# A Perceiver block on one core: the first output projection in two halves, and self attention's products in a new order

### What does this kernel compute?

```python
x = x + _L0_xattn_ref(ctx_1024, _layernorm(x, axis=-1), mask_BxS2_bk0, ...)   # ends with out @ Wout
x = x + _L0_attn_ref(_layernorm(x, axis=-1), W_Q, W_K, W_V, W_O, ...)
x = x + _L0_ffn_ref(_layernorm(x, axis=-1), w_gate, W1, b1, W2, b2)

def _cos_attention(y, W_Q, W_K, W_V, W_O):       # inside _L0_attn_ref, y is a layer norm of x
    q = jnp.einsum('btd,idh->btih', y, W_Q)      # one number for a head and token
    k = jnp.einsum('btd,idh->btih', y, W_K)
    V = jnp.einsum('btd,idh->btih', y, W_V)
    q = jnp.tanh(q) * (PI / 4)
    k = jnp.tanh(k) * (PI / 4)
    cos_k, sin_k = (jnp.cos(k), jnp.sin(k))
    cos_KV = jnp.cumsum(cos_k * V, axis=1)
    sin_KV = jnp.cumsum(sin_k * V, axis=1)
    cos_Q, sin_Q = (jnp.cos(q), jnp.sin(q))
    heads = cos_Q * cos_KV + sin_Q * sin_KV
    cos_K, sin_K = jnp.cumsum(cos_k, axis=1), jnp.cumsum(sin_k, axis=1)
    denom = cos_Q * cos_K + sin_Q * sin_K + COS_EPS
    return jnp.einsum('dhi,btih->btd', W_O, heads / denom)
```

### Which lines change?

All products stay. On TensorE, the first token tile's output projection is split by head pairs: four ahead of the last step's turned probabilities, four behind the last attended step. The first turn_z of self attention moves from the end of both branches to behind the join. The queries and keys are made tile by tile, the first tile's ahead of the second tile's turn. Key sums, turned keys and turned queries move ahead of one, two and three more of the value products. The last two woT pieces are turned behind the weight products, in banks 6 and 7 in place of 2 and 3, and the wait for their copies moves from ahead of the heads to behind them. The experts' second layer, already by halves, has no line in the diff.

```diff
@@ -693,11 +693,12 @@
                     pe.transpose(bank[7][:, d * NQKG:(d + 1) * NQKG], qkg_rows[:, d * P:(d + 1) * P], ident[0:NQKG, 0:NQKG])
                 pe.transpose(bank[7][:, P:P + NV], vec_rows[:], ident[0:NV, 0:NV]).then_inc(small_turned, 1)
 
-            def output_projection(tt):
-                for hp in range(HP):
+            def output_projection(tt, pairs=range(HP)):
+                for hp in pairs:
                     last = pe.matmul(bank[tt][:, 0:D], attnT[:, hp, tt * P:(tt + 1) * P], Wout[:, hp, :],
                                      start=(hp == 0), stop=(hp == HP - 1))
-                last.then_inc(wout_done, 1)
+                if pairs[-1] == HP - 1:
+                    last.then_inc(wout_done, 1)
 
             def turn_z(k, tt):
 
@@ -818,13 +819,13 @@
                 pe.wait_ge(ld_wout, 16)
                 pe.wait_ge(attn_ready, 2)
                 pe.wait_ge(s_evac, 2 * STEPS)
-                output_projection(0)
+                output_projection(0, range(HP // 2))
                 turn_probs(STEPS - 1)
                 attend(STEPS - 2)
                 attend(STEPS - 1)
+                output_projection(0, range(HP // 2, HP))
                 pe.wait_ge(attn_ready, B)
                 output_projection(1)
-                turn_z(0, 0)
 
             def full_path():
                 def free_bank(g):
@@ -959,33 +959,11 @@
                                              aWO[:, d, :].rearrange("p (h i) -> p i h", i=NH)[:, i, :], ident[:], start=True, stop=True)
                 last.then_inc(wo_done, 1)
 
-            pe.wait_ge(ld_awo, 16)
-            turn_wo(0, 4)
-            turn_wo(1, 5)
-
-
             def self_values(tt, n, d):
 
                 return pe.matmul(bank[2 * tt + n][:], zT[:, d, tt * P:(tt + 1) * P], aWV[:, d, n * 512:(n + 1) * 512],
                                  start=(d == 0), stop=(d == DT - 1))
 
-
-            pe.wait_ge(ld_awv, 16 * DT)
-            pe.wait_ge(zt_act, 1)
-            turn_z(0, 1)
-            self_values(0, 0, 0)
-            pe.wait_ge(zt_act, TT)
-            for tt in range(TT):
-                for d in range(DT):
-                    last = pe.matmul(bank[7][:, tt * 2 * NH:(tt + 1) * 2 * NH], zT[:, d, tt * P:(tt + 1) * P],
-                                     qkg_cols[:, d, 0:2 * NH], start=(d == 0), stop=(d == DT - 1))
-            last.then_inc(aqk_done, 1)
-            self_values(0, 0, 1).then_inc(av_done, 1)
-            self_values(0, 1, 0)
-            self_values(0, 1, 1).then_inc(av_done, 1)
-            self_values(1, 0, 0)
-            self_values(1, 0, 1).then_inc(av_done, 1)
-            self_values(1, 1, 0)
 
             def key_sums():
 
@@ -1004,12 +982,34 @@
                                      start=True, stop=True)
                 last.then_inc(done, 1)
 
+            def query_keys(tt):
+
+                for d in range(DT):
+                    last = pe.matmul(bank[7][:, tt * 2 * NH:(tt + 1) * 2 * NH], zT[:, d, tt * P:(tt + 1) * P],
+                                     qkg_cols[:, d, 0:2 * NH], start=(d == 0), stop=(d == DT - 1))
+                return last
+
+            turn_z(0, 0)
+            pe.wait_ge(ld_awo, 16)
+            turn_wo(0, 4)
+            turn_wo(1, 5)
+            pe.wait_ge(zt_act, 1)
+            query_keys(0)
+            turn_z(0, 1)
+            pe.wait_ge(ld_awv, 16 * DT)
+            self_values(0, 0, 0)
+            pe.wait_ge(zt_act, TT)
+            query_keys(1).then_inc(aqk_done, 1)
+            self_values(0, 0, 1).then_inc(av_done, 1)
+            self_values(0, 1, 0)
+            self_values(0, 1, 1).then_inc(av_done, 1)
+            self_values(1, 0, 0)
             key_sums()
+            self_values(1, 0, 1).then_inc(av_done, 1)
             turn_own(k_own, k_own_ready, bank[6][:, 0:P], ident[:], kt_done)
+            self_values(1, 1, 0)
+            turn_own(q_own, q_own_ready, bank[7][:, 384:384 + L], fold[:], qt_done)
             self_values(1, 1, 1).then_inc(av_done, 1)
-            turn_own(q_own, q_own_ready, bank[7][:, 384:384 + L], fold[:], qt_done)
-            pe.wait_ge(v_read, 3)
-            turn_wo(2, 2)
             pe.wait_ge(kt_read, 1)
             pe.wait_ge(wo_evac, 2)
             for n in range(2):
@@ -1019,8 +1019,10 @@
                     pe.matmul(bank[(4, 0)[n] + tt][:], kT_own[at, :],
                               q_spread[at, n * NH // 2:(n + 1) * NH // 2, :].rearrange("p i t -> p (i t)"),
                               start=True, stop=True).then_inc(weights_done, 1)
-            pe.wait_ge(v_read, 4)
-            turn_wo(3, 3)
+                if n == 0:
+                    pe.wait_ge(v_read, 2)
+            turn_wo(2, 6)
+            turn_wo(3, 7)
 
             def heads(tt, n):
 
@@ -1034,12 +1036,12 @@
                                              start=True, stop=True)
                 return last
 
-            pe.wait_ge(wo_evac, 4)
             pe.wait_ge(v_read, 4)
             heads(0, 0)
             heads(0, 1).then_inc(heads_done, 1)
             heads(1, 0)
             heads(1, 1).then_inc(heads_done, 1)
+            pe.wait_ge(wo_evac, 4)
             for tt in range(TT):
                 pe.wait_ge(heads_act, tt + 1)
                 pe.wait_ge(heads_dve, tt + 1)
@@ -1468,8 +1470,8 @@
             act.wait_ge(kt_done, 1)
             act.activation(kT_own[:], bank[6][:, 0:P], ACT.Copy).then_inc(kt_read, 1)
             read_self_values(1, 1)
-            read_wo(2, 2)
-            read_wo(3, 3)
+            read_wo(2, 6)
+            read_wo(3, 7)
             for tt in range(TT):
                 act.wait_ge(heads_done, tt + 1)
                 act.activation(headsT[:, :, tt * P:tt * P + L], bank[2 + 2 * tt][:].rearrange("p (j t) -> p j t", j=JT),
```

### What does the profiler show before the change?

The page is one execution under the profiler, slowest core; times in us unless marked ns, Lnnn a source line. Parts: engine busy times, 40 slices in busy tenths (PEclk is TensorE's granted clock), DMA queues, the critical chain, the costliest instruction groups (busy, mean ns, idle before and its releaser), DMA issues.

```text
span 242.7 us, 5239 instructions
## 1 busy us (share of the span) xinstructions
PE 231.8 (96%) x2032; PEld 197.1 (81%) x2032; DVE 131.1 (54%) x348; ACT 115.6 (48%) x262; POOL 59.1 (24%) x94
## 2 busy tenths in 40 slices
PE   7899999999999999999869989999999999999992
PEld 6799866787777777777754568899998999999991
DVE  3798656546444545446234462322447766868672
ACT  0559621343323232331224320855952878878860
POOL 2668454333444242430130001511200000000000
PEclk9999999999999999999999999999999999999998
DMA  5976000000000000009741405080027488988401
GB/s 162 330 252 223 5 4 0 3 0 3 0 3 0 4 0 3 0 11 228 290 155 31 169 5 171 11 310 29 3 86 256 151 265 286 316 294 282 148 3 47
DMA packets 20864, 27.53 MB, mean 113 GB/s; under 512 B 5464, under 2 KB 16480, under 8 KB 20832
## 3 DMA queue, kind: packets, MB, share of 16 engines
q1 hardware_dynamic: 20480, 26.88, 33.8%
q10 hardware_dynamic: 352, 0.22, 0.3%
HBM read 26.84 MB, written 0.26 MB: 112 GB/s over the span
## 4 chain that ended last, share of the span: by engine, by line
PE 87%; DVE 4%; ACT 2%; POOL 2%; issue 2%; DMA 1%; DVEq 0%; SPq 0%
PE bank L746 12%; PE bank L1119 10%; PE bank L737 9%; PE bank L1195 6%; PE bank L796 6%; PE bank L775 5%; PE bank L761 4%; PE bank L1060 3%; PE bank L1087 3%; PE bank L698 3%; PE bank L679 3%; PE bank L1067 3%; PE bank L1094 3%; PE bank L1201 3%; PE bank L969 2%; PE bank L1049 2%
## 5 line engine op out<-in xcount | busy, mean ns | idle before, releaser
L586 POOL TENSOR_SCALAR p_sb<-p_sb,rrec 128x320 f32<-128x320 f32 x30 | 32.2, 1085 | 49.8 <-DVE rrec L1663 49.8
L1330 ACT ACTIVATE p_sb<-s_sb,nmax_s 128x320 f32<-128x320 f32 x32 | 17.7, 555 | 40.4 <-DVE nmax_s L1649 40.4
L1119 PE MATMUL bank<-xg,eW 128*128 128x128 f32 x224 | 26.2, 275 | 0.0
L1119 PEld LDWEIGHTS bank<-xg,eW 128*128 128x128 f32 x224 | 25.6, 192 | 0.3 <-issue 0.3
L1678 DVE COPY v_ctx<-bank 128x512 f32<-128x512 f32 x16 | 11.1, 691 | 21.9 <-PE bank L746 21.9
L1649 DVE CUSTOM_DVE_ANT_0 s_sb<-bank,neg_mask 128x320 f32<-128x320 f32 x32 | 14.4, 488 | 10.5 <-PE bank L761 10.3
L1506 ACT ACTIVATE hT<-bank,vec_cols 128x128 f32<-128x128 f32 x56 | 18.3, 364 | 3.5 <-PE bank L1119 1.6
L1946 DVE TENSOR_TENSOR eW_low<-eW,eW_high 128x2048 fp32r<-128x2048 f32 x7 | 16.0, 2291 | 3.2 <-ACT eW_high L1512 3.2
L737 PE MATMUL bank<-xT_high,Wk_high 128*128 128x256 f32 x80 | 17.7, 302 | 0.0
L1320 ACT ACTIVATE kT<-bank 128x512 f32<-128x512 f32 x16 | 9.5, 600 | 14.8 <-PE bank L737 14.8
L775 PEld LDWEIGHTS bank<-ident,p_sb 128*128 128x128 f32 x96 | 10.3, 140 | 7.5 <-issue 7.4
(11 more groups left out here) (244 smaller groups left out, 484.2 us busy)
## 6 DMA issues: line engine op xcount, KB each, us to landing
eW<-in_L_ffn_W SPq DMA_DIRECT2D x16, 1024.0 KB, 5.5
aW<-in_L_attn_W SPq DMA_DIRECT2D x2, 1024.0 KB, 6.5
Wq<-in_L_xattn_Wq SPq DMA_DIRECT2D x2, 512.0 KB, 6.1
Wk<-in_L_xattn_Wkv SPq DMA_DIRECT2D x2, 512.0 KB, 7.4
keys<-in_ctx SPq DMA_DIRECT2D x4, 256.0 KB, 3.3
Wv<-in_L_xattn_Wkv SPq DMA_DIRECT2D x1, 1024.0 KB, 8.2
Wout<-in_L_xattn_Wout SPq DMA_DIRECT2D x1, 1024.0 KB, 8.7
aWV<-in_L_attn_W_V SPq DMA_DIRECT2D x2, 512.0 KB, 6.4
```

The lines of the kernel that those rows point to most:

```text
L586: pool.tensor_scalar(here, here, rrec[:, j:j + 1], None, ALU.mult).then_inc(p_scaled, 1)
L1119: last = pe.matmul(bank[f % 4][:, 0:tokens], eW1[k][:, d, f * P:(f + 1) * P], tokens_in[:, d, :], start=(d == 0), stop=(d == DT - 1))
L1330: act.activation(p_sb[:, b % 2, j, data_cols(b)], s_sb[:, j, :], ACT.Exp, bias=nmax_s[:, j:j + 1], scale=-1.0, accum_out=rsum[:, n:n + 1]) ...
```

### What were the times without the change?

| what | before |
|---|---|
| time, median of 3 runs (us) | 244.17 (243.98 to 245.18) |
| time of the profiled execution (us) | 244.48 |
| its span in the trace (us) | 242.7 |
| TensorE busy (us, share of the span) | 231.8, 96% |
| VectorE / ScalarE / GpSimd busy (us) | 131.1 / 115.6 / 59.1 |
| chain that ended last | PE 87%, DVE 4%, ACT 2%, POOL 2%, issue 2%, DMA 1% |
| mean granted TensorE clock | 0.997 |

### What did the forecast say?

TensorE was taken to bound the kernel, busy 96% of the span; four waits (0.70, 0.16, 0.44, 0.70 us) sum to 2.00, so 244.17 - 2.0 gives about 242.2 us, between 241.2 and 243.9.

### What happened to the run time?

The edit saved 1.0% of the run time.

The change is 1.0% faster: 241.74 us (median of five runs, 241.59 to 242.69) against 244.17 (a median of five runs too, 243.98 to 245.18), ratio 0.9897 with a 95% interval of 0.9868 to 0.9926. TensorE has as many instructions as before (2032). The gain is waiting: from the first projection to the heads its idle time fell from 3.83 us (29.36 less 25.53 busy) to 1.20 (26.90 less 25.70).

A forecast was written before the change was run, and what follows sets the result against it.

The forecast's parts named there:

- four of TensorE's waits: TensorE between output projection and heads: waits of 0.70, 0.16, 0.44 and 0.70 us would go, 2.00 us in all.
- what is saved there reaches the end: From output projection to heads: saved time should reach the kernel's end, since the experts behind are a gapless chain of products.
- The three waits behind the join: Self attention: TensorE's waits for second turned tile (0.16 us), turned queries (0.44) and last woT copy (0.70) would go.
- VectorE's wait for the key sums: Self attention: VectorE idled 1.97 us behind six value products; with four ahead, key sums meet sines and cosines just done.
- The margin: Before the heads: VectorE should have finished the weights they wait for about half a microsecond earlier.
- The 0.70 us wait ahead of the second projection: Branch's end: half the first projection, about 1.9 us, would fill TensorE's 0.70 us wait for ScalarE's last attended batch copy.
- The 1.84 us at the join stays: At the join before self attention: TensorE's 1.84 us of "issue" would remain unchanged.
- 0.3 us of work in another place: At the join: turning the first normalised tile moves behind it, about 0.3 us of work merely relocated.
- The rival that the forecast feared, a second stall: Moved instructions start a second 1.84 us stall and the join lengthens as much: about 245.9 us; slower had chance 0.07.

### Why the prediction came out near the time, and where it was wrong

The forecast was 242.2 us, from four of TensorE's waits, 2.00 us in all, that would go while its stall at the join stayed; 241.74 was measured. The main cause is two gains of about equal size. The reorder of self attention's products, run alone, took 243.03 us (ratio 0.9954, 0.9921 to 0.9988). The two edits at the branch's end (the first projection in halves, and the first turned tile, turn_z, moved behind the join), run without it, took 243.20 us (ratio 0.9942, 0.9909 to 0.9975). (Ratios are to runs of the kernel before taken beside each, with medians of 244.11 and 244.50 us.) That what is saved there reaches the end was right: from the first projection to the heads the change is 2.46 us shorter in the traces, and the whole 2.43 by the medians.

**The three waits behind the join (0.16, 0.44 and 0.70 us): right.** They were forecast to go, 1.30 us together; the stretch from the output weight's first turn to the heads shrank by 1.23 us, with 0.04 us of idle time left. VectorE's wait for the key sums, 1.97 us, fell to 0.25, so its chain of denominators runs beside two value products. The margin was forecast too wide: VectorE's weights were to be done half a microsecond ahead of the heads, and the last of the four was done 0.07 us ahead (139.74 and 139.81). The heads' first products ask for the first of them alone, which was there at 137.68.

**The 0.70 us wait ahead of the second projection: removed, but not a gain of its own.** With the projection in halves as the only edit the kernel took 244.59 us (ratio 1.0020, 0.9993 to 1.0047). TensorE reached the end of the branch 0.84 us earlier and stood 2.64 us at the join in place of 1.84. With the move of turn_z alone the kernel took 243.38 us (ratio 0.9972, 0.9949 to 0.9994). Whether the halves add anything to that move stays open, as this interval and that of both together overlap.

**"The 1.84 us at the join stays": wrong, and the step that failed.** The forecast took the stall as a length that follows the last product, and the first turned tile (turn_z) as 0.3 us of work in another place. Its two products took 0.22 us in the branch and 0.44 behind it, but they are not what counts. What sets the stall's end is the last wait inside the branch. In the kernel before that was turn_z's wait for the first normalised tile, which ended at 121.42 us; the first product behind the join came at 125.18. From its timeline:

```profile
121.01 0.41 DVE L1548 TENSOR_SCALAR z_sb<-x,ln_mv,ln_r 128x256 f32<-128x256 f32 x1 [0.97 <-POOL ln_r L529]
...
125.18 2.12 PE L958 MATMUL bank<-ident,aWO 128*64 128x128 f32 x32 [1.84 <-issue]
```

In the changed kernel it is the wait for the last attended batch, which ended at 117.63:

```profile
117.03 0.60 ACT L1337 ACTIVATE attnT<-bank 128x512 f32<-128x512 f32 x1 [1.02 <-PE bank L797]
...
123.52 0.44 PE L708 MATMUL bank<-ident,z_sb 128*128 128x128 f32 x2 [1.16 <-issue]
```

The table has this for every kernel that ran (us; the wait is over when the tile or the attended batch is written, by the timelines):

| kernel | last wait in the branch over | first product behind the join | between | stall |
|---|---|---|---|---|
| before | 121.42, normalised tile | 125.18 | 3.76 | 1.84 |
| halves alone | 121.43, normalised tile | 125.14 | 3.71 | 2.64 |
| the change, that wait put back | 121.41, normalised tile | 125.03 | 3.62 | 2.75 |
| new order alone | 120.25, normalised tile | 124.15 | 3.90 | 0.56 |
| turn behind the join alone | 119.68, attended batch | 123.82 | 4.14 | 0.37 |
| halves and turn | 117.55, attended batch | 123.87 | 6.32 | 1.59 |
| the change | 117.63, attended batch | 123.52 | 5.89 | 1.16 |
| the change, a load moved | 117.93, attended batch | 122.66 | at most 4.73 | none |

The stall is anything from none to 2.75 us, but the time from the wait's end is 3.6 to 4.1 us in the first five kernels, where a 1 MB load (the gelu layer's first weight) had landed when the wait ended, or had at most 0.06 MB left. Putting that one wait back into the changed kernel, with no product behind it, took the time from 241.74 to 244.73 us, more than the change had gained: 1.5 us by the later start, and 1.5 us by the clock, granted at 0.53 in the 3.57 us after the idle time. So the gain of moving turn_z is not work moved, it is a wait taken out of the stretch ahead of a jump.

What happens after the wait shows on the queues of the transfers. For the kernel before, the summary of the DMA queues between the wait's end and the first product (columns: packets, MB, share of 16 engines):

```profile
q8 instruction: 1, 0.02, 2.1%
q14 instruction: 1, 0.01, 0.6%
```

Code is loaded there. The Trainium skill says in "Runtime: NRT & Kernel Launch", section "Instruction fetch mechanics", that a taken branch to code outside the current two pages forces a load of that page before execution goes on. The traces agree, with a packet of 0.02 MB on an instruction queue (q8) in that stretch. In the first five kernels of the table this packet starts 0.94 to 1.03 us after the wait's end, takes 1.13 to 1.44 us, and the first product follows 1.55 to 1.67 us after it has landed. The records name queues and no engines, so that this packet is TensorE's is inferred from these times alone.

In the changed kernel the wait ends while that 1 MB load is on its way. Its DMA strip from the wait's end (117.63) to the first product (123.52), in 40 slices of 0.15 us, in tenths:

```profile
DMA  9899999999952812000002000000000000000008
...
q8 instruction: 2, 0.03, 3.8%
q14 instruction: 2, 0.02, 0.9%
```

The engines are full for the first 1.7 us, and the first product comes 5.89 us after the wait, not about 4. With that load alone issued after the projections, the stall was gone and the time 240.54 us (four runs, 240.21 to 240.77, all below the change's 241.59 to 242.69; ratio to before 0.9825, 0.9748 to 0.9903). That the load delays the first product is thus shown by a run. How the delay splits is not: the two 16 KB packets on q8 in this stretch start 1.58 and 1.97 us after the wait's end, lie over each other and take 2.14 and 1.41 us, and which of them is TensorE's is not known.

**The sum.** 2.00 was forecast and 2.43 measured. It came out near in part by luck: the 1.30 behind the join was 1.23 for the reason given, but the 0.70 of the halves stood in the place of what moving a wait out of the branch made possible (0.76 us on the projection and 0.47 at the join). The rival that the forecast feared, a second stall, did not come.

### What carries over to other kernels?

A stall at a join that "waits for nothing" is not a constant: look for the last wait ahead of the jump, and move waits (with the work that needs them) behind it, so that the code is on its way while the last products run. Keep bulk loads out of the stretch in which that code is fetched. And a wait removed upstream of such a stall is worth nothing until the stall's own start moves, so price the two together.

### What did the runs show of the hardware that was not expected?

TensorE's instruction stream ran far ahead of its products: with the 1 MB load issued behind the projections, the code behind the join was there before the last 16 products of the branch had ended, within 4.73 us of the last wait. "Advanced Engine Details and Errata" of the Trainium skill, section "Engine Queue Depths", gives TensorE a queue of 64. The last projection has 16 products and 16 weight loads, which would fit; no run here shows the queue's depth.

An idle time of 2.75 us, in the changed kernel with the one wait put back, was followed by a granted clock of 0.53 for 3.57 us. One of 2.64 us, in the kernel with the projection in halves alone, was followed by none of it (the next 2.14 us were granted at 1.00). These are one profiled execution each; of ten runs of the former, two had a mean granted clock of 0.996 and 0.997 and took 243.33 and 243.03 us, so there the clock seems to have stayed up. VectorE has a stall of its own behind the same branch: it idled 5.15 us until 118.93 in the kernel before, and 3.73 us until 117.76 in the profile of the new order alone. TensorE's first product behind the join came 1.03 us earlier there (124.15 for 125.18), though no edit of that kernel aims at it; why VectorE's idle time differs stays open.
